# ViT tower on one core: the causal mask moves from TensorE into VectorE's maximum, and the constants move to GpSimd

## The diff under test

The mask matmuls of `causal` are gone. In the causal layer `maximum` becomes four instructions, one a head, each of which adds the mask to the scores, writes the sum to a new tile `masked` in SBUF, and keeps the row's maximum; the second layer's `maximum` is as it was. The mask tile is float32 and 197 keys wide. The fills go to GpSimd after it has issued the first loads, except for four small ones that VectorE keeps. The order of several calls in the bodies of SyncE, TensorE, ScalarE, GpSimd and VectorE changes, and with it some slots `z` and what their writers wait for.

```diff
-        mask_s = sb("mask_s", [HALF + 1, 2, HALF + 1], BF16)
+        mask_s = sb("mask_s", [HALF + 1, 2, TOK])
+        masked = sb("masked", [HALF + 1, 2 * GH, TOK])
...
-            def causal(z, a, which):
-
-                r = ROWS[a]
-                for k in range(2):
-                    dst = ps[0:r, 2 * z + k, 0:2 * TOK].rearrange("p (h c) -> p h c", h=2)
-                    pe.matmul(dst[:, :, a * ROWS[0]:a * ROWS[0] + r], idb_s[0:r, 0:r],
-                              mask_s[0:r, which, 0:r].unsqueeze(1).to_broadcast([r, 2, r]), start=True, stop=False,
-                              skip_group_check=True)
...
-                if s == 0:
-                    causal(z, a, a)
...
-                                   Ks[s][0:SR, hd, image_cols(b, 0, keys)], start=(s == 1), stop=True,
-                                   skip_group_check=(s == 0))
+                                   Ks[s][0:SR, hd, image_cols(b, 0, keys)], start=True, stop=True)
...
-                dve.tensor_reduce(mx[0:ROWS[a], b, a, GH * g:GH * (g + 1)].rearrange("p (k h) -> p k h", k=2),
-                                  score_slot(z, ROWS[a], 0, keys), AX_X, ALU.max).then_inc(max_done[s].sem, 1)
+                if s == 1:
+                    dve.tensor_reduce(mx[0:ROWS[a], b, a, GH * g:GH * (g + 1)].rearrange("p (k h) -> p k h", k=2),
+                                      score_slot(z, ROWS[a], 0, keys), AX_X, ALU.max).then_inc(max_done[s].sem, 1)
+                    return
+                r, half = ROWS[a], GH * (u % 2)
+                if u > 1:
+                    dve.wait_ge(max_done[s].sem, max_done[s].at(n, u - 1))
+                elif later(n):
+                    dve.wait_ge(max_done[s].sem, max_done[s].at(n - 1, 11 + u))
+                hold_wait(dve)
+                for h in range(GH):
+                    last = dve.tensor_tensor_reduce(masked[0:r, half + h, 0:keys],
+                                                    ps[0:r, 2 * z + h // 2, (h % 2) * TOK:(h % 2) * TOK + keys],
+                                                    mask_s[0:r, a, 0:keys], 1.0, -BIG, ALU.add, ALU.max,
+                                                    accum_out=mx[0:r, b, a, GH * g + h:GH * g + h + 1])
+                last.then_inc(max_done[s].sem, 1)
...
                 if live(i1):
                     qk2(i1, 0)
-                if live(i2):
-                    pass1(0, i2, 5, 1, ((max_done[0], i2, 4),))
+                if live(i0):
+                    pass2(1, i0, 5, 1, 0, ((max_done[0], i2, 4), (exp_done[1], i0, 11),))
+                if live(i2):
+                    pass1(0, i2, 5, 1, ((max_done[0], i2, 5),))
...
+                if i == -3:
+                    fills = [(gT[:, :, :], 0.0), (V[0][:, :, :, :], 0.0), (V[1][:, :, :, :], 0.0),
...
+                    for k, (dst, value) in enumerate(fills):
+                        pool.memset(dst, value).then_inc(init_done.sem, 1)
+                        pool.wait_ge(init_done.sem, k + 1)
...
+            for tile, value in ((ve[0], 1.0), (ve[1], 1.0), (ve[2], 1.0), (half_s, -0.5)):
+                dve.memset(tile[:, :, :], value).then_inc(ones_set.sem, 1)
+            dve.wait_ge(ones_set.sem, 4)
             dve.memset(xb[SHIFT // 2:SHIFT, :, :, :], 1.0).then_inc(bias_row.sem, 1)
-            fills = [(gT[:, :, :], 0.0), (V[0][:, :, :, :], 0.0), (V[1][:, :, :, :], 0.0),
...
-            for k, (dst, value) in enumerate(fills):
-                dve.memset(dst, value).then_inc(init_done.sem, 1)
-                dve.wait_ge(init_done.sem, k + 1)
```

More of the change, by code:

```diff
@@ L183, in vit_tower @@
         bias_row = cnt("bias_row", 0)
+        ones_set = cnt("ones_set", 0)
         init_done = cnt("init_done", 0)
@@ L247, in vit_tower @@
                      (wgl_s[:, :, :], wgl), (rank_s[:, :], rank8), (wlora_s[:, :], wlora), (wo_s[1][:, :, :], wo2)]
-        N_INIT = 20
+        N_INIT = 16
         def score_slot(z, n, lo, cols):
@@ L330, in body @@
                 if live(i0):
-                    stack(1, i0, 2, 0)
+                    stack(1, i0, 1, 1)
                     stack(1, i0, 1, 2)
@@ L359, in body @@
                     stack(1, i1, 0, 0)
-                    stack(1, i1, 1, 0)
                     stack(1, i1, 0, 1)
                     stack(1, i1, 0, 2)
-                    stack(1, i1, 1, 1)
+                    stack(1, i1, 1, 0)
+                    stack(1, i1, 2, 0)
             sp.dma_start(w1_s[:, :, :], w1).then_inc(w1_in.sem, 16)
@@ L479, in body @@
                     zero(i1, 2, 0)
-                    zero(i1, 2, 1)
                 if live(i2):
@@ L483, in body @@
                 if live(i1):
+                    zero(i1, 2, 1)
                     zero(i1, 3, 0)
@@ L522, in _ @@
                 body(i)
+                if i == -3:
+                    fills = [(gT[:, :, :], 0.0), (V[0][:, :, :, :], 0.0), (V[1][:, :, :, :], 0.0),
+                             (mx[:, :, :, :], 0.0), (comb[:, :, :], 1.0), (O[0][:, :, :], 1.0), (O[1][:, :, :], 1.0),
+                             (lg[:, :, :], 0.0), (Ks[0][SR:SR + PARTS, :, :], 1.0), (Ks[1][SR:SR + PARTS, :, :], 1.0),
+                             (nT2[:, :, :], 1.0), (P[:, :, :], 0.0),
+                             (V[0][:, :, :, HD:HD + 1], 1.0), (V[1][:, :, :, HD:HD + 1], 1.0),
+                             (packed[0][:, :, :], 1.0), (packed[1][:, :, :], 1.0)]
+                    assert len(fills) == N_INIT
+                    for k, (dst, value) in enumerate(fills):
+                        pool.memset(dst, value).then_inc(init_done.sem, 1)
+                        pool.wait_ge(init_done.sem, k + 1)
             with pool.Fori(LOOP_FROM, LOOP_TO) as i:
@@ L768, in body @@
                     pass2(0, i1, 1, 0, 0, ((exp_done[0], i1, 1),))
+                    pass2(0, i1, 1, 1, 1, ((exp_done[0], i1, 2),))
                 if live(i2):
                     patch(i2, 1, 1)
-                if live(i1):
-                    pass2(0, i1, 1, 1, 1, ((exp_done[0], i1, 2),))
-                if live(i2):
                     second(i2, 0)
@@ L780, in body @@
                     v2(i0, 0, ((h1_copied, i2, 1), (rest_done[1], i0, 3),))
-                    pass1(1, i0, 0, 0, ((exp_done[0], i1, 5), (exp_done[1], i_1, 11),))
+                    pass1(1, i0, 0, 0, ((exp_done[0], i1, 5), (exp_done[1], i_1, 12),))
                 if live(i1):
@@ L788, in body @@
                     pass2(0, i1, 4, 1, 0, ((exp_done[0], i1, 8),))
-                if live(i2):
-                    turn_n1(i2, 0, ((v_copied[1], i0, 1), (h1_copied, i2, 1),))
-                if live(i1):
                     av(0, i1, 3, ((av_copied[0], i1, 2),))
                     pass2(0, i1, 5, 0, 1, ((exp_done[0], i1, 9),))
-                    pass2(0, i1, 5, 1, 0, ((exp_done[0], i1, 10),))
+                if live(i0):
+                    pass1(1, i0, 1, 0, ((exp_done[0], i1, 10), (max_done[1], i0, 1),))
+                if live(i1):
                     av(0, i1, 4, ((av_copied[0], i1, 3),))
-                if live(i0):
-                    pass1(1, i0, 1, 1, ((exp_done[0], i1, 11), (exp_done[1], i_1, 12),))
+                    pass2(0, i1, 5, 1, 1, ((exp_done[0], i1, 11),))
                 if live(i2):
@@ L800, in body @@
                 if live(i0):
-                    pass1(1, i0, 2, 0, ((exp_done[0], i1, 12), (max_done[1], i0, 1),))
-                    pass1(1, i0, 3, 1, ((max_done[1], i0, 2),))
+                    pass1(1, i0, 2, 0, ((max_done[1], i0, 2),))
+                    pass1(1, i0, 3, 1, ((exp_done[0], i1, 12), (exp_done[1], i_1, 10),))
                 if live(i1):
@@ L810, in body @@
                 if live(i_1):
-                    project(1, i_1, 0, ((n1T_copied, i2, 1), (v_copied[1], i0, 1), (added[1], i_2, 1),))
+                    project(1, i_1, 0, ((v_copied[1], i0, 1), (added[1], i_2, 1),))
+                if live(i0):
+                    turn_max(1, i0, 0, ((av_copied[0], i1, 6), (av_copied[1], i_1, 6),))
+                if live(i_1):
                     project(1, i_1, 1, ((h1_copied, i2, 2), (rest_done[1], i0, 2), (v_copied[1], i_1, 2),))
@@ L814, in body @@
                     pass1(1, i0, 6, 0, ((max_done[1], i0, 5),))
-                    turn_max(1, i0, 0, ((av_copied[0], i1, 6), (av_copied[1], i_1, 6),))
+                if live(i2):
+                    turn_n1(i2, 0, ((added[1], i_1, 1), (v_copied[1], i0, 1), (h1_copied, i2, 1),))
+                if live(i0):
                     pass1(1, i0, 7, 1, ((max_done[1], i0, 6),))
@@ L824, in body @@
                 if live(i2):
-                    qk1(i2, 0, ((added[1], i_1, 1), (n1T_copied, i2, 1),))
+                    qk1(i2, 0, ((n1T_copied, i2, 1),))
                 if live(i0):
                     pass2(1, i0, 0, 0, 1, ((max_done[1], i0, 10),))
+                if live(i2):
+                    qk1(i2, 1, ((n1T_copied, i2, 2),))
+                if live(i0):
                     pass1(1, i0, 11, 0, ((max_done[1], i0, 11),))
```

(95 more changed lines are left out.)

## What the kernel has to compute

```python
h = _L0_tok_ref(x, ...)                      # patches, LayerNorm, GELU, linear
h = concatenate([cls_tok, h], axis=1)        # 197 tokens of 192 channels
# first attention: causal
score = einsum('bhqd,bhkd->bhqk', q, k) / sqrt(dh)
score = score + where(triu(ones((S, S)), k=1), -1e9, 0.0)
attn = softmax(score)
h = h + (attn @ v) @ wo.T
# second attention: qkv = xf @ Wqkv.T + delta of the top 2 experts, no mask
h = h + attention(qkv) @ Wproj.T + bproj
```

## Baseline

| | before |
|---|---|
| median of 3 runs | 4974.27 us (4966.73 to 4984.15) |
| profiled execution, time and span | 4980.65 us, 4979.0 us |
| granted TensorE clock, mean | 0.977 |
| PE busy | 4620.7 us (93%), 41344 matmuls |
| DVE busy | 3096.4 us (62%), 7253 instructions |
| ACT busy | 2408.9 us (48%) |
| POOL busy | 1868.4 us (38%) |

### Its profile

One profiled execution on the slowest core, in us unless ns is written; L12 is line 12 of the kernel. 1 busy time (PEld: TensorE's weight loads), 2 busy tenths in 40 slices (PEclk: granted clock), 3 DMA queues, 4 the chain that ended last, 5 costly groups with the idle time before them and its releaser, 6 DMA issues. The chain is left out here.

```text
span 4979.0 us, 127158 instructions
## 1 busy us (share of the span) xinstructions
PE 4620.7 (93%) x41344; PEld 3756.8 (75%) x41344; DVE 3096.4 (62%) x7253; ACT 2408.9 (48%) x4414; POOL 1868.4 (38%) x2948
## 2 busy tenths in 40 slices
PE   5899999999999999999999999999999999999996
PEld 4677777777777777777777777777777777777774
DVE  4556666666666666666656656656666666666653
ACT  1444544544544544554554555445445455455452
POOL 2333443443433433433433433433333434333331
PEclk8899999999999999999999999999999999999997
DMA  3344444444544544544544544554444444444431
GB/s 65 67 87 89 86 86 88 88 85 87 89 84 86 89 85 86 88 87 84 89 87 85 89 87 84 89 88 80 88 90 81 88 89 84 87 89 86 86 80 41
DMA packets 504371, 419.97 MB, mean 84 GB/s; under 512 B 115646, under 2 KB 485445, under 8 KB 504318
## 3 DMA queue, kind: packets, MB, share of 16 engines
q1 hardware_dynamic: 468798, 337.86, 32.7%
q0 software_dynamic: 24576, 77.09, 12.7%
q10 hardware_dynamic: 10944, 4.33, 0.5%
HBM read 118.61 MB, written 21.80 MB: 28 GB/s over the span
## 5 line engine op out<-in xcount | busy, mean ns | idle before, releaser
L1185 DVE TENSOR_REDUCE mx<-ps 98x4 f32<-98x788 f32 (+2 forms) x1536 | 1288.1, 870 | 579.9 <-PE ps L695 575.8
L990 ACT ACTIVATE P<-ps 99x788 f32<-99x788 f32 (+2 forms) x1536 | 1082.2, 742 | 218.9 <-PE ps L722 195.2
L541 PE MATMUL ps<-w_s,xb 112*98 112x192 f32 x4096 | 774.2, 343 | 34.1 <-DVE xb L1268 33.7
L722 PE MATMUL ps<-Qs,Ks 99*99 99x197 bf16 (+2 forms) x6144 | 665.8, 245 | 134.9 <-DMA Qs<-mT 97.7
L695 PE MATMUL ps<-Ks,Qs 96*98 96x197 bf16 (+2 forms) x6144 | 738.2, 243 | 54.1 <-DVE mx L1185 30.8
L722 PEld LDWEIGHTS ps<-Qs,Ks 99*99 99x99 bf16 (+1 forms) x6144 | 534.5, 127 | 329.5 <-issue 205.9
L413 POOL CAST parts<-rest 128x396 bf16<-128x396 f32 x384 | 197.7, 515 | 1544.4 <-DVE rest L1178 1544.4
L541 PEld LDWEIGHTS ps<-w_s,xb 112*98 112x98 f32 x4096 | 721.7, 258 | 59.5 <-issue 53.3
L695 PEld LDWEIGHTS ps<-Ks,Qs 96*99 96x99 bf16 (+1 forms) x6144 | 550.9, 126 | 132.6 <-DVE mx L1185 80.5
L743 PE MATMUL ps<-P,V 128*32 128x197 f32 x12288 | 614.9, 318 | 37.6 <-POOL P L450 33.9
L980 ACT ACTIVATE O<-ps 128x197 f32<-128x197 f32 x768 | 258.2, 336 | 636.1 <-PE ps L743 626.6
(11 more groups left out here) (99 smaller groups left out, 6539.7 us busy)
## 6 DMA issues: line engine op xcount, KB each, us to landing
Qs<-parts SPq DMA_DIRECT2D x768, 99.0 KB, 3.3
Ks<-parts SPq DMA_DIRECT2D x768, 99.0 KB, 3.5
xb<-in_x POOLq DMA_DIRECT2D x384, 196.0 KB, 7.3
Qs<-parts SPq DMA_DIRECT2D x768, 49.5 KB, 2.7
Ks<-parts SPq DMA_DIRECT2D x768, 49.5 KB, 2.3
packed<-O SPq DMA_DIRECT2D x512, 74.2 KB, 2.7
spread<-inv_dram SPq DMA_DIRECT2D x512, 74.2 KB, 2.3
out<-outb SPq DMA_DIRECT2D x256, 73.5 KB
```

The costliest lines, as they stand in the source:

```text
L541: mm = pe.matmul(ps[0:HALF, 6 + b, a * D:(a + 1) * D], xb[:, b, 7 * a:7 * a + 7, q:q + PATCH * (GRID - 1) + 1:PATCH], w1_s[:, q, :], start ...
L722: mm = pe.matmul(ps[0:r, 2 * z + h // 2, c0 + lo:c0 + TOK], Ks[s][0:SR + PARTS, hd, tile_cols(2 * b + a)], Qs[s][0:SR + PARTS, hd, image_c ...
L990: nc.scalar.activation(dst, score_slot(z, ROWS[a], lo, TOK - lo), ACT.Exp, scale=SCALE).then_inc(exp_done[s].sem, 1)
L1185: dve.tensor_reduce(mx[0:ROWS[a], b, a, GH * g:GH * (g + 1)].rearrange("p (k h) -> p k h", k=2), score_slot(z, ROWS[a], 0, keys), AX_X, AL ...
```

## A guess before measuring

The prediction took TensorE, busy for 93% of the span, to bound the kernel. From 4974 us it took 133 for the masks, added 45 of new waits and took 5 at the start: about 4881 us, range 4805 to 4970.

## Measured

The edit cost 2.8% of the run time.

The changed kernel takes 5112.18 us (median, 5093.8 to 5121.01) where the kernel before took 4970.5 us in the same comparison: a ratio of 1.0279, 95% interval 1.0262 to 1.0297. It is slower by about 142 us; 4881 us was forecast.

A forecast was written before the change was run, and what follows sets the result against it.

The forecast's parts named there:

- at most 1.44 us a group of four heads: VectorE's causal maxima: four instructions of 197 keys take at most 1.44 us where one took 0.97.
- 45 us of new waits: TensorE waits anew for the maxima and their way back into Q: about 0.7 us a pair, 45 us in all.
- The rival named as strongest: VectorE's add-write-maximum instruction takes 0.5 us a head, not 0.26 to 0.36; kernel near 5400 us; chance of slower 0.12.
- The causal stage: Causal pass 1 stretches over nearly 20 us in a pair; VectorE has gaps there, but two slots give little room.
- 133 us lie on TensorE's path, 45 us come back as waits.: Dropping 24 mask matmuls a pair saves TensorE about 133 us over 64 pairs; new waits for maxima return 45 us.
- The start gains 5 us.: At the start, fills on GpSimd let TensorE begin earlier; 5 us counted as gained, GpSimd's speed at them left open.

## Review

### Why the prediction was wrong

**The main cause: VectorE's loop grew to 305 instructions and began at a place in its program from which it was fetched again in every round.** Each group of four heads became four instructions, each with a read of the accumulator, and one more for a semaphore; that took the loop from 209 to 305 instructions. In the changed kernel VectorE stood still for 3.2 us at each of its 58 back edges and for 0.9 us more shortly behind, and the instruction queue moved 317 packets where it had moved 22. With 40 idle instructions put ahead of the loop and nothing else changed, the gaps and the packets (27) went and the time fell from 5112 us to 4912 us: 200 us, more than the whole loss of 142. In the reverse, 239 idle instructions ahead of the loop of the kernel before with the mask's move alone brought 319 packets, the gaps and 160 us, of which some 13 us are a later start. The loop of 209 instructions had no gaps in the two kernels that have it; whether it could have them at another place was not tried.

The Trainium skill, page "Runtime: NRT & Kernel Launch", section "Instruction fetch mechanics", says that most engines keep 32 KiB of instructions, refilled in blocks of 16 KiB or 256 instructions, and that a taken branch to a block not held waits for its fetch. The traces agree as far as they go: by that figure, as an estimate, a loop of 305 spans two or three blocks depending on where it begins, and one offset of the program (187 to 203 instructions past a block's start) makes three blocks of exactly the kernels that had gaps. The size of a block itself no run here measured, and the 290 packets more, five a round of 8.2 KB, are two and a half such blocks a round and not three, so how the fetch goes in detail stays open.

**How 3.2 us on an engine busy for 63% reached the end.** The back edge lies just before the last causal maximum of a pair, for which TensorE waits twice (86.1 and 90.1 us in all; with the loop shifted the first is gone and 2.0 us are left of the second). In the round looked at, TensorE idled for 2.4 us within 2.8 (2419.3 to 2422.1), and the mean granted clock of the windows at and behind it was 0.84 and 0.73, which is part at 2.4 GHz and part at 1.2 GHz; sixteen patch matmuls took 4.61 us instead of 3.0. With small matmuls put into the two waits, the granted clock there was 1.00, the patches took 3.04 us and the kernel 5002.7 us: 109 of the 200 us go by the clock. Page and trace add up too: against the kernel with the loop shifted, TensorE was idle for 106 us more and busy for 104 us more, with the same matmuls. Its idle time grew by less than these two waits, since others shrank: the one for the second layer's maxima from 65.8 us in the shifted kernel to 3.5, the one for the maxima's transfer into Q from 46.2 to 3.9.

**The step that failed.** The prediction priced the work added to VectorE, an engine busy for 62%, by the length of its instructions alone: at most 1.44 us a group of four heads, and 45 us of new waits. The length was right (0.36 us a head of 197 keys, 0.26 us of 99). Put at nothing, and without a reason, was whether VectorE's instructions would arrive: that cost 200 us. No row of before could show a gap of that kind, but the diff shows one instruction becoming four in a group, 12 times a round. The rival named as strongest, 0.5 us a head, did not happen. (The causal stage, for which the prediction counted nearly 20 us of a pair, took 17.2 us in the pair read, from 2422.51 to 2439.74; the outcome did not hang on it.)

**"133 us lie on TensorE's path, 45 us come back as waits."** This sum for taking the masks off TensorE was mis-sized as well. With the loop well placed, the mask's move in the new order of calls ends at 4912 us against 4894 with the mask on TensorE: 18 us lost where 88 were to be won. Between these two, TensorE's busy time fell by only 40.6 us (4588.8 to 4548.2) and its idle time grew by 57 us; the wait for the row maxima ahead of `pass2` alone grew from 24.5 us to 65.8. The mean granted clock went from 0.978 to 0.965, which over 4900 us is, as an estimate, 64 us. In the old order the move gave 94.5 us of busy time and took 99 us of idle time, and the time rose by 13 us; there the same wait grew from 23.8 us to 57.5, and one of 27.3 us for VectorE's remainders (`rest`) came in. So TensorE's work, taken away, turned into waits, for VectorE above all, that the 45 us did not cover. That shortening one of them would bring the masks' time back was not tried.

**"The start gains 5 us."** Too much: the first transposes began 1.5 us earlier (44.85 us after 46.38). GpSimd had done its fills by 32.2 us, about when VectorE had, so its speed was not the limit; the transposes then waited for a weight's load.

**The new order was not priced.** The prediction has no term for the changed order of the calls. With the mask on TensorE, the new order and the fills give 4894 us against 4971. So the loss divides into 77 us gained by order and fills, 18 us lost by the mask's move, and 200 us lost by the place of VectorE's loop: 141 us, as measured.

### What to carry to other kernels

When a change adds instructions to a looped engine, count the loop, and look in the page at the instruction queue's packets and in the list of waits for idle time put down to "issue" once a round: neither shows in the busy share. If it is there, shift the loop by some idle instructions before judging the change itself; here 40 of them were worth 4%. Where the engine is waited for at the start they cost something too: 239 of them held VectorE for 21.1 us. And an engine's work that is removed comes off the end only where the next wait in its order does not grow with it: undo one part alone before crediting any part.

### What the runs showed of the hardware that was not expected

The same loop costs some 145 to 200 us more or less by where it begins in the program: 40 instructions' difference, 820 against 860, decides it. Idle time of TensorE cost nearly as much again in the lower clock behind it (106 us more idle, 104 us more busy with the same matmuls), and matmuls that nobody reads, put into that time, brought 109 us back. GpSimd's large constant fills were little slower than VectorE's: 0.78 us against 0.72 for 98x792 float32, and 2.73 against 2.69 for 128x3152.
